# Splitting a projection around the memory update, and other PSUM banks for the turned reads, in a segment-recurrent attention layer

## What was changed

1. In the even segments the last quarter of the projection (bank 3, second half of the contraction: 3 of the 12 matmuls) moves from ahead of `write_memory` to behind it.
2. The turned reads of two heads go to banks 5 and 4 instead of 4 and 6. Bank 5 holds the turned keys until ScalarE has copied them, so TensorE now waits for `kn_ready` ahead of the first of these transposes: at s = 0 for the last keys of group n, at s = 2 for the first keys of group m. The waits for `sc_taken`, which guarded bank 6, go away, also the wait for `at_ready` in `score`.

```diff
-            PROJECT = ((2, 0), (2, 1), (3, 0), (3, 1))
+            PROJECT_FIRST = ((2, 0), (2, 1), (3, 0))
...
                 if not (m.first and h == 0):
                     pe.wait_ge(sc_taken, m.upto(GH, h))
-                if h < 2 and m.i >= 2:
-                    pe.wait_ge(at_ready, Group(m.i - 2).upto(GH, 2 * h + 2))
...
                     if o is not None and s in (0, 2):
                         if s == 0:
+                            if n is not None:
+                                pe.wait_ge(kn_ready, n.upto(GH, GH))
                             if not o.first:
                                 pe.wait_ge(acc_ready, o.upto(1, 0))
-                        elif m is not None:
-                            pe.wait_ge(v_ready, m.upto(NBLK, 2))
                         else:
-                            pe.wait_ge(at_ready, o.upto(GH, 2))
-                        turn_read(o, s, 4)
-                        if s == 0:
-                            if n is not None:
-                                pe.wait_ge(sc_taken, n.upto(GH, GH))
-                        elif m is not None:
-                            pe.wait_ge(sc_taken, m.upto(GH, 1))
-                        turn_read(o, s + 1, 6)
+                            if m is not None:
+                                pe.wait_ge(v_ready, m.upto(NBLK, 2))
+                                pe.wait_ge(kn_ready, m.upto(GH, 1))
+                            else:
+                                pe.wait_ge(at_ready, o.upto(GH, 2))
+                        turn_read(o, s, 5)
+                        turn_read(o, s + 1, 4)
                     if m is not None:
                         if s % 2 == 0:
-                            for bank, c in PROJECT:
+                            for bank, c in PROJECT_FIRST:
                                 project(m, s // 2, bank, c)
...
                     if n is not None and s < NUPD:
                         write_memory(n, s)
+                    if m is not None and s % 2 == 0:
+
+                        project(m, s // 2, 3, KC - 1)
                     if n is not None and s == 0:
                         turn_probs(n, GH - 1)
...
-                        add_read(o, s, 4)
-                        add_read(o, s + 1, 6)
+                        add_read(o, s, 5)
+                        add_read(o, s + 1, 4)
```

## The computation

```python
def step(carry, seg):
    mem, z = carry
    qq, kk, vv = seg
    sigma_q = jax.nn.elu(qq) + 1.0
    scores = jnp.einsum('bhsk,bhtk->bhst', qq, kk) / scale
    scores = jnp.where(causal_mask, scores, -jnp.inf)
    att_dot = jax.nn.softmax(scores, axis=-1) @ vv
    att_mem = sigma_q @ mem / (sigma_q @ z)
    sigma_k = jax.nn.elu(kk) + 1.0
    delta = vv - sigma_k @ mem / (sigma_k @ z)
    mem_new = mem + jnp.einsum('bhsk,bhsv->bhkv', sigma_k, delta)
    z_new = z + sigma_k.sum(axis=-2, keepdims=True).transpose(0, 1, 3, 2)
    att = beta * att_mem + (1.0 - beta) * att_dot
    out = att.reshape(Bsz, SEG, H * DV) @ Wo
    return ((mem_new, z_new), out)
```

## Where the time went without the edit

| what | value |
| --- | --- |
| time, median of 3 runs | 2920.71 us (2916.93 to 2922.94) |
| profiled execution: its time, its span | 2916.93 us, 2915.1 us |
| TensorE busy, whole span | 2534.8 us (87%) |
| TensorE busy from 1500 to 1800 us (gate work on VectorE in the same windows) | 285.94 of 300 us |
| TensorE busy from 1800 to 2100, 2100 to 2400 and 2400 to 2700 us | 300.00 of 300 us each |
| VectorE busy from 1500 to 1800, from 2100 to 2400 us | 258.18, 212.48 us |
| granted TensorE clock from 1450 to 2850 us | 1.00 |

### One profiled run, no edit

One profiled execution on the slowest core, in us unless ns is written; L12 is line 12 of the kernel. 1 busy time (PEld: TensorE's weight loads), 2 busy tenths in 40 slices (PEclk: granted clock), 3 DMA queues, 4 the chain that ended last, 5 costly groups with the idle time before them and its releaser, 6 DMA issues.

```text
span 2915.1 us, 50196 instructions
## 1 busy us (share of the span) xinstructions
PE 2534.8 (87%) x17636; PEld 1897.0 (65%) x17636; DVE 1997.5 (69%) x6442; ACT 1575.9 (54%) x2853; POOL 802.9 (28%) x891
## 2 busy tenths in 40 slices
PE   4888499999999553449999999999999999999998
PEld 2444143343443243337888889999999999999997
DVE  3222477777777338868888987676767676767675
ACT  1444277777777412225556556555555555555553
POOL 3666345522212156411111111111111111111111
PEclk9999699999999876669999999999999999999999
DMA  2444455544333264340121121101110102010100
GB/s 83 136 138 141 139 167 189 185 150 121 108 107 89 63 219 161 119 154 36 39 81 41 56 103 34 39 23 39 66 39 23 39 23 82 23 39 23 39 12 10
DMA packets 137540, 246.16 MB, mean 84 GB/s; under 512 B 23504, under 2 KB 96720, under 8 KB 132176
## 3 DMA queue, kind: packets, MB, share of 16 engines
q1 hardware_dynamic: 123344, 215.18, 22.6%
q0 software_dynamic: 13952, 27.82, 3.1%
HBM read 158.42 MB, written 84.49 MB: 83 GB/s over the span
## 4 chain that ended last, share of the span: by engine, by line
PE 46%; DVE 7%; issue 2%; ACT 1%; DMA 0%; SPq 0%; POOL 0%; DVEq 0%; POOLq 0%
PE ps L1441 10%; PE ps L1534 7%; PE ps L1517 6%; PE ps L1505 6%; PE ps L1427 5%; PE ps L1494 4%; PE ps L1476 2%; PE ps L1463 2%; PE ps L1524 2%; PE ps L1485 2%; DVE m_delta L1766 1%; DVE m_mem L1775 1%; ACT m_eq L1614 0%; DVE m_sk L1721 0%; DVE m_rowmax L1730 0%
## 5 line engine op out<-in xcount | busy, mean ns | idle before, releaser
L786 DVE CUSTOM_DVE_ANT_0 a_masked<-ps,a_behind 128x128 bf16<-128x128 f32 (+3 forms) x1024 | 446.7, 487 | 139.0 <-PE ps L672 137.3
L758 ACT ACTIVATE a_p<-ps 128x1024 f32<-128x1024 f32 (+2 forms) x384 | 338.2, 882 | 149.4 <-PE ps L697 147.7
L1441 PE MATMUL ps<-m_xT,m_wqk 128*128 128x512 f32 x1536 | 390.9, 403 | 13.0 <-DVE m_own L1940 10.9
L1393 POOL TENSOR_TENSOR m_pr<-m_near,m_prec 128x512 f32<-128x512 f32 x128 | 133.7, 1045 | 794.8 <-DVE m_prec L1740 794.8
L1441 PEld LDWEIGHTS ps<-m_xT,m_wqk 128*128 128x128 f32 x1536 | 280.2, 189 | 71.4 <-DVE m_own L1940 11.2
L1642 ACT ACTIVATE m_am<-ps,m_rd 64x128 f32<-64x128 f32 x896 | 263.0, 356 | 93.5 <-DVE m_rd L1761 90.9
L672 PE MATMUL ps<-a_k,a_q 96*128 96x128 bf16 (+3 forms) x1024 | 232.7, 309 | 85.3 <-DVE a_rowmax L786 46.7
L1775 DVE TENSOR_TENSOR m_mem<-m_mem,ps 128x258 f32<-128x258 f32 x448 | 185.7, 423 | 154.6 <-PE ps L1517 149.9
L1517 PEld LDWEIGHTS ps<-m_delta,m_kn 128*128 128x128 f32 x1792 | 239.2, 190 | 38.8 <-issue 8.5
L1517 PE MATMUL ps<-m_delta,m_kn 128*128 128x129 f32 x1792 | 251.8, 278 | 8.9 <-ACT m_am L1642 4.7
L1505 PE MATMUL ps<-m_mem,m_sg 128*128 128x129 f32 x1792 | 239.9, 276 | 16.2 <-DVE m_mem L1775 16.0
(11 more groups left out here) (248 smaller groups left out, 4680.3 us busy)
## 6 DMA issues: line engine op xcount, KB each, us to landing
m_xT<-xt_dram SPq DMA_DIRECT2D x32, 1024.0 KB, 4.9
parts<-p_part SPq DMA_DIRECT2D x192, 128.0 KB
a_q<-parts SPq DMA_DIRECT2D x64, 192.0 KB
a_k<-parts SPq DMA_DIRECT2D x64, 192.0 KB
values<-p_v SPq DMA_DIRECT2D x16, 544.0 KB, 4.7
a_v<-values SPq DMA_DIRECT2D x64, 136.0 KB
outs<-a_o POOLq DMA_DIRECT2D x256, 34.0 KB
a_q<-parts SPq DMA_DIRECT2D x64, 128.0 KB
```

Source lines behind the costliest of these rows:

```text
L758: nc.scalar.activation(pt[u % 2][:, h0:h0 + n, START[k]:START[k + 1]], src, ACT.Exp, scale=float(HD) ** -0.5).then_inc(exp_done, 1)
L786: last = nc.vector.tensor_tensor_reduce(masked[:, to:to + wide], ps[:, 4 + at % 2, h * wide:(h + 1) * wide], behind[:, S - wide:S], 1.0, - ...
L1441: last = nc.tensor.matmul(ps[:, bank, :], weights, x, start=(c == 0 and n == 0), stop=(c == KC - 1 and n == 2))
```

## Expected

TensorE was taken to set the time where the change acts, with no work removed, so only waits could move. The terms summed as 31 + 4 - 11 - 12 = +12 us, giving 2933 us, range 2916 to 2949 us.

## Timing with the edit

Slower: a run takes 0.76% more time than it did.

The changed kernel took 2940.81 us (median of 6 runs, 2938.44 to 2945.22) against 2918.81 us for the kernel before (6 runs): 22 us more, a ratio of 1.0076 with a 95% interval of 1.0062 to 1.0088. The spans of the profiled executions are 2938.0 and 2915.1 us, 22.9 us apart. The mean granted TensorE clock is the same in both, 0.943.

What follows compares the result with a forecast made beforehand.

Steps and rivals of the forecast that it cites:

- the wait for kn: At s = 0 in 31 windows, read transposes wait for ScalarE's copy of the turned keys: 1.0 us each, 31 us added.
- the wait for delta: Behind the value projections at s = 1 and 3, eight write matmuls lose a hidden 0.19 us: 12 us back at most.
- waits longer for am: The memory write comes 0.7 us sooner after its read, so six waits grow by 0.7 us each: 4 us added.
- the wait for the updated memory: At even segments, three projection matmuls (0.70 us) stand in TensorE's gap ahead of a memory read: about 11 us back.

## Afterwards

### Why the prediction was right, and where one of its terms was wrong

**The main cause.** The change made the kernel 22 us slower because TensorE, which is never idle in most of the layer, now waits once in each of 31 windows for ScalarE to copy the turned keys out of bank 5, before it may write the turned reads there. The profile puts 25.9 us of idle time in front of these transposes down to that copy; by the length of the windows, with the change of banks alone, it costs 1.08 to 1.10 us in each. The waits that the change took away show up once in the profile before, with 0.2 us. With the change of banks alone the kernel took 2952.07 us against 2920.51 us, so this part costs more than the whole change, and with the split of the projection alone it took 2914.82 us, so the other part gains a little. Windows without gate work show how the two add: 48.97 us before, 50.07 with the banks alone, 48.60 with the split alone, 49.68 with both; 1.10 - 0.37 = 0.73 against 0.71. Windows without gate work are those behind the first eight, in which VectorE has only the attention to do.

**Forecast: the wait for kn, ScalarE's copy of the turned keys, costs 1.0 us in 31 windows, 31 us.** Right, and by the right mechanism; measured 1.08 to 1.10 us. It could be read from the trace before: the key transposes, the last work of the window, began at 2227.27 us, the copy ended at 2228.64 us behind another copy of ScalarE, and the read transposes had begun at 2227.70 us. All that could fill the gap stands behind the wait in TensorE's own stream. With the bank that is free taken first, so that four transposes run during the wait, the idle time fell from 0.83 to 0.40 us and the kernel took 2929.61 us, against 2940.81 us for the whole change: the cost is the uncovered part of the copy, not the bank.

**Forecast: the wait for delta hidden in the memory writes behind the value projections, 0.19 us at s = 1 and s = 3, vanishes, 12 us back.** Right. Those eight write matmuls took 1.24 us before and 1.05 to 1.08 us after, and the split alone shortens every window without gate work by 0.37 us. The reason can be read from VectorE's rows, counted from the start of the value projection at s = 1: the write of s = 0 comes 0.7 us earlier, so the memory update starts 2.19 us ahead of that point instead of 1.49, and the second half of the next delta starts 2.38 us behind it instead of 2.69, although k itself comes later.

**Forecast: the memory write, which comes 0.7 us sooner, waits longer for am, ScalarE's copy of the memory reads out of banks 0 and 1; 4 us.** Right in kind and near in size at s = 2: 0.65 us became 1.23 us there, some 3.5 us in the six windows that had this wait. A new wait of the same kind at s = 4 was not foreseen; it belongs to the next step.

**Forecast: three moved matmuls fill the wait for the updated memory, 0.70 us of each of 16 waits, 11 us back.** Wrong; it gave nothing in sum. Matmuls taken from ahead of the write and put behind it don't add work between one memory read and the next; they only split it otherwise. That helps only if the update comes earlier for it. Here it doesn't, since VectorE reaches the update when it has finished the pieces of gate work that stand ahead of it in its stream. At s = 6 the wait was 0.88 us before and 0.89 after. At s = 4 it fell from 1.00 to 0.49 us, and 0.52 us for am appeared in front of the write. In the stretch from 1250 to 1850 us the wait for the memory shrank by 3.5 us in all, from 14.7 to 11.2, and the waits for am at s = 4 took 3.6 us. With the split alone the two waits together took 23.3 us against 18.6 us before. When the gate pieces of segments 4 and 6 were put behind the memory update, with the rest of the change in place, the wait for the memory was gone altogether (from 11.2 us to none), which shows what it had been waiting for. The time of that kernel, a ratio of 1.0065 (1.0045 to 1.0086), doesn't settle how much this is worth.

**The sum.** The forecast was +12 us, the result +22 us, inside the range. The direction came out for the right reason, the wait for kn. The missed term is 11 us, which alone brings the forecast to +23 us. That this is within 1 us of the result is partly luck, as small things cancel in the rest: the wait for kn cost some 0.1 us more in each window than the forecast had, while the window in which the projection weights of the next four heads are loaded took 0.11 us less than before instead of some 1.3 us more, since TensorE waits there for something else (2.07 us before, 0.68 us after, and from 0.49 to 2.05 us in the kernels of the experiments; what sets this was not followed up), and in the last window the wait for kn comes ahead of a wait for the probabilities from GpSimd, which fell from 1.1 to 0.3 us.

The page "Perfetto Trace Analysis" of the Trainium skill, section "Matmuls", advises to rotate independent groups of matmuls through different PSUM banks, so that the copy out of one overlaps the matmuls of the next. The trace agrees: in the kernel that turns the first head's reads into bank 4 while bank 5 is copied out, 0.43 us of the 0.83 us idle were covered. The same page, section "Identifying the Most-Contended Engine", warns that the busy share of matmuls is not a good measure of how close a kernel is to the engine's limit, because they are pipelined. The trace agrees as well, since TensorE read as busy for 300.00 of 300 us before the change, and the split alone still took 0.37 us out of every window without gate work.

### What to carry to other kernels

When a buffer is given to another use, look up in the trace when its last reader ends and what the writing engine could do until then; on an engine without idle time the difference is paid in full at each turn, and the order of two independent uses can cover part of it, here nearly half. To fill a wait, bring work in from outside the stretch between the two points that depend on each other; moving it from one place in that stretch to another gives nothing, unless what is waited for is itself set off earlier. Where a fully busy engine shows a group that takes longer in one place than in another (1.24 against 1.05 us for the same eight matmuls), the difference is a wait that the idle column doesn't show.

### What the runs showed that was not expected

- A split of twelve matmuls into nine and three with another kind between them costs nothing that can be measured: from the projection to the end of the next memory read at an even segment it is 5.02 us in both kernels' chains, and the windows came out shorter by just the hidden wait.
- The windows without gate work of one kernel repeat within about 0.03 us, so effects of 0.2 us per window can be read from one profile, while the runs of the same kernel spread over several microseconds.
- A wait of TensorE costs more than the idle time that is shown for it: 1.10 us in a window, with 0.83 us shown. The idle time is counted from the modelled end of the group before, 0.60 us after its start, while without a wait the next group starts 0.43 us after it. So from start to start the wait is 1.00 us (1.43 against 0.43). The rest is small: the eight read transposes behind it take 0.85 us from their start to the next group's, against 0.80 us, and those at s = 2, which don't wait, 0.82 against 0.79.
